# The last layer normalisation moved into the head of the stream stage, with 1/sd multiplied into z

## The chip, the cores and the metric

The kernel runs on one core of a Trainium2 chip. The metric is device time in microseconds for one execution, the median of the runs. A core has five engines with a queue of instructions each: TensorE (PE, with its weight loads as PEld), VectorE (DVE), ScalarE (ACT), GpSimd (POOL) and SyncE (SP), which here issues nearly all DMAs. Engines wait for one another with semaphores only.

## What is computed

Two transformer layers over 32 sequences of 68 tokens with 192 features (T = 2176 tokens). The change touches the last part only: the last normalisation and the product-key feed-forward block behind it.

```python
x = _layernorm(h)                      # mean and variance over 192 features
z = einsum('nd,sdr->nsr', x, P)        # 8 spaces of 16 features: 128 rows
scores = einsum('nsr,smr->nsm', z, C)  # 64 keys in each space
topv, topi = top_k(scores, 4); w = softmax(topv)
h1 = gelu(einsum('nsr,nskrh->nskh', z, W1[topi]) + b1[topi])
yl = einsum('nskh,nskhr->nskr', h1, W2[topi]) + b2[topi]
comb = einsum('nskr,nsk->nsr', yl, w)
out = h + gelu(comb @ G1 + g1b) @ G2 + g2b
```

The kernel computes all 64 small networks of a space for every token and weighs them, with weight zero outside the best four.

## The kernel before

Activations are kept feature-major: hT is [96, 2, 2176], two halves of 96 features on 96 partitions, tokens along the free dimension. Tokens are taken in 8 slices of 272 columns (SL, NSL). The program is a row of stages, each a block of its own in which every engine has a hand-written queue; at the end of a block all engines meet.

**The normalisation stage** (L247 to L344) is called four times; the fourth call (L2220, "ln4_") stands between the spikes stage and the stream stage. GpSimd adds the two halves of hT (L284), TensorE averages them with a [96, 96] operand of 1/192 (L334), VectorE centres into xn (L308), ScalarE squares (L293), VectorE adds the two halves (L304), and TensorE accumulates each slice's variance into its own row of an [8, 272] bank (L326, an operand of 8 columns). TensorE's order is average j, variance j-2. After the last variance ScalarE takes the root (L296) and VectorE the reciprocal (L315) for all tokens at once on 8 rows. Then per slice TensorE spreads row j onto 96 rows (L343, the constant "spread"), and VectorE multiplies xn (L318), in two alternating banks.

**The stream stage** (L1503 to L2146) has a head and a loop. In the head TensorE projects slices of xn to z (project, L1990, 96x128 operands), ScalarE copies z out of PSUM (L1859), TensorE looks up the scores of blocks of 128 tokens against all keys (scores, L2001) and ScalarE copies them (L1792). Three blocks (N0) are done in the head. VectorE finds the maxima (L1906) and marks the best four (L1917), GpSimd subtracts the maximum (difference, L1729 and L1730), ScalarE takes exponentials (L1797, L1798), and VectorE masks, normalises and splits the weights into three bf16 parts (L1925 to L1634, here called a weighing). TensorE flips them (L2007, L2026), ScalarE copies the flips out (L1805 to L1815) and SP stores them to DRAM (L1642, L1644). Beside this z itself is split into three bf16 parts for four quarters of the tokens: cast on ScalarE (L1848), rest on GpSimd (L1739), part on ScalarE (L1854), last on GpSimd (L1745). SP stores the parts (L1683) and reads them back in another layout (moving, L1664). GpSimd also fills rows of the two zmov buffers with ones (L1758). When all three blocks are stored, SP reads the weights of the first tile (weights, L1656), and the loop over five tiles starts, in which each engine goes through 128 steps per tile with the work for later blocks put between at fixed steps.

The orders that matter, in the head before: TensorE projects slice 0, looks up blocks 0 and 1, projects slice 1, looks up block 2, then projects slices 2 to 7 in four banks. GpSimd does the three differences, then rests and lasts. VectorE does maxima and marks of all three blocks, then three weighings. SP stores z parts for all quarters before it stores block 0.

The constant "spread" is loaded in the first stage (L49), with the other constants, behind the pixels and hT.

## Time and profile before

| | us |
|---|---|
| median of 3 runs | 1635.31 (1633.14 to 1637.93) |
| the profiled execution | 1631.51 |
| its span | 1629.7 |
| TensorE busy | 1391.1 (85%) |
| VectorE busy | 793.3 (49%) |
| ScalarE busy | 554.4 (34%) |
| GpSimd busy | 519.0 (32%) |

The span is the time from the first to the last instruction in the trace. Times of rows count from the span's start. Busy shares are over the whole span and mix stages with different limits; the stretch that the change touches is from about 1050 to 1125, some 75 us. "Granted clock" is TensorE's clock as a share of 2.4 GHz: 1.00 or 0.50, and a mean in between when a window holds both.

### The profile page before, as it was taken

Reading aid. Unit: us, or ns where it says so; the run is one execution under the profiler, and the core shown is the slowest. Engines: PE = TensorE matmul, PEld = TensorE weight load, DVE = VectorE, ACT = ScalarE, POOL = GpSimd, SP = SyncE. Lnnn points to the kernel's source line nnn. Section 1 sums busy time; section 2 is a strip of 40 time slices with the busy share of each in tenths; the row PEclk is TensorE's granted clock in tenths of the full one; section 3 lists DMA queues with packets and bytes.
Section 4 is the critical chain, followed back from the end, with each engine's and each line's share of the span. In section 5 each row is a group of like instructions: output and inputs, shape, how many; then the busy total and the mean of one; then the engine's idle time right before and its main releaser. Section 6 shows DMA issues by size and latency. Waiting matters only on the chain. (4 is left out here: it accounts for less than half of the span.)

```text
span 1629.7 us, 25633 instructions
## 1 busy us (share of the span) xinstructions
PE 1391.1 (85%) x9667; PEld 819.7 (50%) x9667; DVE 793.3 (49%) x1928; ACT 554.4 (34%) x928; POOL 519.0 (32%) x594
## 2 busy tenths in 40 slices
PE   1988899999898795999996759875889899898898
PEld 0652577777386684888885235432232332222232
DVE  3333345556456411222221465555857668567575
ACT  0222333342230010111110110034766667666665
POOL 3710000010200475323222130233454544635443
PEclk9985579999599897999998579866989899898999
DMA  9300000000024034444553043016344244252542
GB/s 222 91 1 1 1 2 3 2 3 2 0 68 106 12 103 107 113 98 113 126 132 91 19 79 43 0 52 162 76 99 128 61 129 116 70 148 57 149 100 61
DMA packets 86270, 119.98 MB, mean 74 GB/s; under 512 B 30368, under 2 KB 76304, under 8 KB 84256
## 3 DMA queue, kind: packets, MB, share of 16 engines
q1 hardware_dynamic: 75591, 106.47, 26.4%
q0 software_dynamic: 8192, 6.98, 2.6%
q10 hardware_dynamic: 2364, 4.89, 1.2%
q8 instruction: 78, 1.28, 0.3%
q14 instruction: 45, 0.37, 0.1%
HBM read 100.33 MB, written 17.97 MB: 73 GB/s over the span
## 5 line engine op out<-in xcount | busy, mean ns | idle before, releaser
L1940 DVE TENSOR_TENSOR space<-space,st_p_w 128x448 f32<-128x448 f32 (+1 forms) x480 | 281.6, 606 | 164.9 <-PE st_p_w L2052 124.3
L1826 ACT ACTIVATE space<-st_p_h 128x896 f32<-128x896 f32 (+1 forms) x320 | 275.1, 896 | 163.1 <-PE st_p_h L2039 119.1
L1754 POOL TENSOR_TENSOR space<-space 128x448 f32<-128x448 f32 (+1 forms) x160 | 177.0, 1108 | 251.6 <-PE st_p_c L2078 93.9
L2052 PE MATMUL st_p_w<-st_wts,sel 96*128 96x448 bf16 (+1 forms) x480 | 175.4, 366 | 19.4 <-DVE space L1940 13.9
L2039 PE MATMUL st_p_h<-st_zmov,w1mov 99*128 99x448 bf16 (+1 forms) x640 | 178.9, 362 | 11.5 <-ACT space L1826 9.2
L2078 PE MATMUL st_p_c<-space,st_w 128*32 128x448 f32 (+1 forms) x1280 | 162.0, 568 | 14.2 <-POOL space L1754 13.2
L2052 PEld LDWEIGHTS st_p_w<-st_wts,sel 96*128 96x128 bf16 x480 | 47.0, 98 | 204.5 <-DVE space L1940 158.7
L1182 POOL DMA_INDIRECT y<-ex_yo,index x48 | 72.3, 1506 | 176.8 <-DVE ex_yo L1222 140.6
L1200 ACT ACTIVATE ex_sg<-ex_p_g 128x272 f32<-128x272 f32 x96 | 38.1, 397 | 257.6 <-PE ex_p_u L1255 257.6
L1264 PE MATMUL ex_p_y<-space,ex_hid 128*91 128x192 f32 (+1 forms) x576 | 99.0, 331 | 24.8 <-DVE ex_yo L1222 16.6
L1217 DVE TENSOR_TENSOR ex_hid<-ex_sg,ex_p_u 128x272 f32<-128x272 f32 x96 | 42.1, 438 | 154.0 <-ACT ex_sg L1200 154.0
L1264 PEld LDWEIGHTS ex_p_y<-space,ex_hid 128*91 128x91 f32 (+1 forms) x576 | 91.1, 160 | 30.8 <-DVE ex_yo L1222 16.9
L1255 PE MATMUL ex_p_g<-ex_xT,space 96*128 96x272 f32 x384 | 105.8, 398 | 0.5 <-ACT ex_xT L1193 0.5
L1255 PE MATMUL ex_p_u<-ex_xT,space 96*128 96x272 f32 x384 | 105.3, 397 | 0.0
L2039 PEld LDWEIGHTS st_p_h<-st_zmov,w1mov 99*128 99x128 bf16 x640 | 63.8, 101 | 56.7 <-issue 12.9
L1255 PEld LDWEIGHTS ex_p_u<-ex_xT,space 96*128 96x128 f32 x384 | 74.2, 193 | 15.6
L1255 PEld LDWEIGHTS ex_p_g<-ex_xT,space 96*128 96x128 f32 x384 | 73.6, 193 | 15.2 <-ACT ex_xT L1193 0.8
L516 POOL TENSOR_TENSOR at_fid<-at_fsq 68x68 f32<-68x68 f32 x32 | 10.4, 324 | 202.8 <-ACT at_fsq L548 202.8
L1222 DVE TENSOR_SCALAR ex_yo<-ex_p_y,ex_rows 91x192 f32<-91x192 f32 (+1 forms) x48 | 19.8, 414 | 103.9 <-PE ex_p_y L1264 83.6
L582 ACT ACTIVATE at_prob<-at_p_s 68x816 f32<-68x816 f32 x32 | 27.1, 846 | 113.0 <-PE at_p_s L665 113.0
L656 PE MATMUL at_p_m<-xn,const_w_qk 96*128 96x272 f32 x180 | 58.8, 454 | 0.0
L1172 POOL DMA_INDIRECT ex_rows<-rows,index x48 | 50.5, 1051 | 25.9 <-issue 15.8
(313 smaller groups left out, 2210.0 us busy)
## 6 DMA issues: line engine op xcount, KB each, us to landing
space<-wf SPq DMA_DIRECT2D x128, 224.0 KB, 3.7
space<-in_we_gu SPq DMA_DIRECT2D x16, 1152.0 KB, 7.5
space<-in_we_d SPq DMA_DIRECT2D x16, 576.0 KB, 9.0
space<-wf SPq DMA_DIRECT2D x32, 192.0 KB, 3.4
wt<-st_wT SPq DMA_DIRECT2D x17, 288.0 KB, 2.8
st_wts<-wt SPq DMA_DIRECT2D x24, 168.0 KB, 3.0
w1mov<-w_parts SPq DMA_DIRECT2D x6, 512.0 KB
st_zmov<-z_parts SPq DMA_DIRECT2D x24, 112.0 KB, 4.1
```

The costliest lines, as they stand in the source:

```text
L656: mm = pe.matmul(p_proj[bank], w_qk[:, k, v, c, :], xn[:, k, g * SL:(g + 1) * SL], start=(k == 0), stop=(k == KD - 1))
L1172: pool.indirect_dma_start(out=rows[0:ST[r], e, r, :], out_offset=None, in_=dram["rows"], in_offset=bass.IndirectOffsetOnAxis(ap=index[0:ST ...
L1182: pool.indirect_dma_start(out=dram["y"], in_=yo[e % 2][0:ST[r], r, :], in_offset=None, out_offset=bass.IndirectOffsetOnAxis(ap=index[0:ST[ ...
L1217: dve.tensor_tensor(hid[u][:, f, :], sg[:, f % 2, :], p_u[f % 2][:], ALU.mult).then_inc(s_hid, 1)
L1255: mm = pe.matmul(p[f % 2][:], w_gu[u][:, k, v, unit], xT[u][:, k, :], start=(k == 0), stop=(k == KD - 1))
L1264: mm = pe.matmul(p_y[r % 2][0:ST[r], :], hid[u][:, f, r * SW:r * SW + ST[r]], w_d[u][:, f, :], start=(f == 0), stop=(f == FC - 1))
L1754: pool.tensor_tensor(hw[4 * at % 8][:, 0:width(t)], g[2 * at % 3][:, 0, 0:width(t)], wb[at % 4][:, 0:width(t)], ALU.mult).then_inc(s_hwp, 1)
L1826: act.activation(g[at % 3][:, :, 0:width(t)], p_h[at % 2][:, :, 0:width(t)], ACT.Gelu_apprx_tanh).then_inc(s_g, 1)
L1940: dve.tensor_tensor(hw[at % 8][:, 0:width(t)], g[at // 2 % 3][:, m % 2, 0:width(t)], p_w[(by_dve(quad, x) - 1) % 2][:, 0:width(t)], ALU.mu ...
L2039: mm = pe.matmul(p_h[i % 2][:, y, 0:width(t)], w1mov[:, s, c * 128:(c + 1) * 128], zmov[t % 2][:, s, 0:width(t)], start=True, stop=True)
L2052: pe.matmul(p_w[k % 2][:, 0:width(t)], sel[:, c % 8, :], wts[:, 2 * s + c // 8 - HB, 0:width(t)], start=True, stop=True).then_inc(s_pw, 1)
L2078: mm = pe.matmul(p_c[32 * x:32 * x + 32, 0:width(t)], w2[:, 2 * x + hg, c, :], hw[(4 * at + x) % 8][:, 0:width(t)], start=False, stop=(q = ...
```

## The change

The fourth call of the normalisation stage is removed, and its work becomes the beginning of the stream stage. The centring stays as it was, but xn is no longer multiplied by 1/sd: z is projected from the centred xn, and 1/sd, spread onto 128 rows, is multiplied into z. Projections use two banks instead of four. The averaging operand has 128 columns instead of 96, the variance operand 128 instead of 8 (120 of them zero), so that root and reciprocal have 128 rows, and the spreading operand is [128, 128] for each slice; the constant grows from [8, 8, 96] to [128, 8, 128], and the earlier users take a part of it. GpSimd's additions have four buffers instead of two. The spreads use the banks of p_w[1] and p_c; blocks 0 and 2 share the bank p_l.

The queues of the head are written anew. In full, except for declarations and unchanged helpers:

```diff
-            for j in range(2):
-                pool.memset(zmov[j][96:KZ], 1.0).then_inc(s_ones, 1)
+            pool.memset(mean_w[:], 1.0 / D).then_inc(s_c, 1)
...
+            for j in range(NSL):
+                add_halves(j)
+            pool.memset(zmov[0][96:KZ], 1.0).then_inc(s_ones, 1)
+            pool.memset(zmov[1][96:KZ], 1.0).then_inc(s_ones, 1)
             pool.wait_ge(s_ones, 2)
-            for i in range(N0):
-                difference(i)
-            for c in range(2):
+            rest(0)
+            difference(0)
+            last(0)
+            difference(1)
+            rest(1)
+            difference(2)
+            last(1)
+            for c in range(2, 4):
                 rest(c)
-            for c in range(4):
+            for c in range(2, 4):
                 last(c)
-                if c < 2:
-                    rest(c + 2)
...
+            def square(j):
+                act.wait_ge(s_cen, j + 1)
+                if j >= 2:
+                    act.wait_ge(s_sqs, j - 1)
+                act.activation(sq[j % 2][:], xn[:, :, slices(j)], ACT.Square).then_inc(s_sq, 1)
+            def project_copy(j):
+                act.wait_ge(s_pz, j + 1)
+                act.copy(z[:, slices(j)], p_z[j % 2]).then_inc(s_raw, 1)
             act.copy(ident_b[:], ident[:]).then_inc(s_id, 1)
+            act.wait_ge(s_c, 4)
             for j in range(NSL):
-                act.wait_ge(s_pz, j + 1)
-                act.copy(z[:, j * SL:(j + 1) * SL], p_z[j % 4]).then_inc(s_z, 1)
-                if j < 2:
-                    copy_scores(2 * j)
-                if j == 0:
-                    copy_scores(1)
-                if j in (1, 3):
-                    cast(j // 2)
-            for i in range(N0):
-                exponentials(i)
+                square(j)
+            act.wait_ge(s_var, NSL)
+            act.activation(sd[:], p_var, ACT.Sqrt, bias=eps[:]).then_inc(s_sd, 1)
+            for j in range(3):
+                project_copy(j)
+            copy_scores(0)
+            copy_scores(1)
+            project_copy(3)
+            copy_scores(2)
+            cast(0)
+            exponentials(0)
+            project_copy(4)
+            part(0)
+            exponentials(1)
+            project_copy(5)
+            cast(1)
+            exponentials(2)
+            project_copy(6)
+            project_copy(7)
+            part(1)
             for c in range(2, 4):
                 cast(c)
-            for c in range(4):
+            for c in range(2, 4):
                 part(c)
...
+            def project_scale(j):
+                dve.wait_ge(s_raw, j + 1)
+                dve.wait_ge(s_spr, j + 1)
+                dve.tensor_tensor(z[:, slices(j)], z[:, slices(j)], p_rstd[j % 2], ALU.mult).then_inc(s_z, 1)
+            center(0)
+            for j in range(1, NSL):
+                center(j)
+                squares(dve, j - 1)
+            squares(dve, NSL - 1)
+            dve.wait_ge(s_sd, 1)
+            dve.reciprocal(rstd[:], sd[:]).then_inc(s_rstd, 1)
+            for j in range(3):
+                project_scale(j)
             for i in range(N0):
                 maxima(i)
                 mark(i, 0)
                 mark(i, 1)
-            for i in range(N0):
-                mask(i)
-                normalize(dve, i)
-                first_rest(dve, i)
-                second_rest(dve, i)
+                if i == 0:
+                    project_scale(3)
+            for j in range(4, NSL):
+                project_scale(j)
+            weigh(0)
+            weigh(1)
+            weigh(2)
...
+            def variance(j):
+                pe.wait_ge(s_sqs, j + 1)
+                pe.matmul(p_var, row_w[:, NSL - 1 - j:NSL + 127 - j], sqs[j % 2][:],
+                          start=(j == 0), stop=(j == NSL - 1)).then_inc(s_var, 1)
             def project(j):
-                if j >= 4:
-                    pe.wait_ge(s_z, j - 3)
+                pe.wait_ge(s_cen, j + 1)
+                if j >= 2:
+                    pe.wait_ge(s_raw, j - 1)
...
+            def spread_out(j):
+                pe.wait_ge(s_rstd, 1)
+                if j >= 2:
+                    pe.wait_ge(s_z, j - 1)
+                pe.matmul(p_rstd[j % 2], spread[:, j, :], rstd[:], start=True, stop=True).then_inc(s_spr, 1)
...
+            for j in range(NSL):
+                average(j)
+                if j >= 2:
+                    variance(j - 2)
+            variance(NSL - 2)
+            variance(NSL - 1)
             project(0)
-            for i in range(N0):
-                if i * 128 // SL != (i * 128 + 127) // SL:
-                    project(1)
-                scores(i)
-            for j in range(2, NSL):
-                project(j)
-            pe.wait_ge(s_z, NSL)
+            project(1)
+            spread_out(0)
+            spread_out(1)
+            project(2)
+            scores(0)
+            scores(1)
+            spread_out(2)
+            project(3)
+            scores(2)
+            for j in range(3, NSL):
+                spread_out(j)
+                if j + 1 < NSL:
+                    project(j + 1)
...
-            layernorm_stage(nc, sb, ps, sem, dram, const, hT, xn, "ln4_", spent_later)
...
-    pl["spread"] = np.repeat(np.eye(NSL, dtype=np.float32)[:, :, None], DK, 2)
+    pl["spread"] = np.repeat(np.eye(128, NSL, dtype=np.float32)[:, :, None], 128, 2)
```

The clearing of used semaphores, which the removed stage did on SP, is done on SP at the start of the spikes stage.

## Rows read from the trace of the kernel before

**Rows 1.** Timeline, last normalisation: start us, us, engine, line, operation, tiles [idle before].
```profile
1052.71 3.37 PE L334 MATMUL ln_p_mean<-ln_both,ln_mean_w 96*96 96x272 f32 x6 [3.59 <-POOL ln_both L284]
...
1057.02 1.22 PE L334 MATMUL ln_p_mean<-ln_both,ln_mean_w 96*96 96x272 f32 x2
...
1058.18 1.08 PE L326 MATMUL ln_p_var<-ln_sqs,ln_row_w 96*8 96x272 f32 x2
...
1070.11 0.48 ACT L296 ACTIVATE ln_sd<-ln_p_var,ln_eps 8x272 f32<-8x272 f32 x1 [1.79 <-PE ln_p_var L326]
1070.62 1.84 DVE L315 RECIPROCAL ln_rstd<-ln_sd 8x272 f32<-8x272 f32 x1 [1.83 <-ACT ln_sd L296]
...
1080.76 0.72 DVE L318 TENSOR_TENSOR space<-space,ln_p_rstd 96x544 f32<-96x544 f32 x1 [0.19 <-PE ln_p_rstd L343]
```

**Rows 2.** Timeline of the stream's head, first projections and lookups.
```profile
1081.80 2.15 PE L1990 MATMUL st_p_h<-space,const_w_p 96*128 96x272 f32 x4 [1.08 <-PEq L250]
...
1087.84 1.08 PE L1990 MATMUL st_p_h<-space,const_w_p 96*128 96x272 f32 x4
...
1089.40 1.12 PE L2001 MATMUL st_p_w<-const_keys,st_z 128*128 128x512 f32 x2 [0.48 <-ACT st_z L1859]
```

**Rows 3.** Timeline, weights and flips of the first blocks, to the weight loads.
```profile
1098.54 0.19 DVE L1925 TENSOR_REDUCE st_den<-st_e 128x8 f32<-128x32 f32 x1 [2.68 <-ACT st_e L1798]
...
1110.99 0.17 DVE L1925 TENSOR_REDUCE st_den<-st_e 128x8 f32<-128x32 f32 x1
...
1114.56 1.06 PE L2007 MATMUL st_p_w<-st_ident_b,st_wp 128*96 128x128 bf16 x8 [1.54 <-DVE st_wp L1634]
...
1116.91 1.01 ACT L1805 COPY st_wT<-st_p_w 96x1024 bf16<-96x1024 bf16 x1 [2.94 <-DMA wf<-st_wfT]
...
1121.97 1.31 SPq L1656 DMA_DIRECT2D st_wts<-wt  x3
```

**Rows 4.** Windows: length, busy (count) per engine, granted clock (PEclk), DMA share, GB/s.
```profile
50.00:60.00 10.00, 10.00 (x43) 6.69 (x42) 3.30 (x2) 2.51 (x2) 9.82 (x10) 1.00 0.77 180
960.00:962.00 2.00, 2.00 (x6) 0.79 (x4) 0.55 (x1) 0.00 (x0) 0.00 (x0) 0.66 1.00 379
1056.00:1060.00 4.00, 4.00 (x9) 1.00 (x8) 2.20 (x4) 1.57 (x3) 1.51 (x2) 0.50 0.00 0
```

**Rows 5.** Timeline of the spikes stage, its first matmuls.
```profile
954.42 3.91 PE L1438 MATMUL sk_p_q<-xn,const_sk_w_q 96*96 96x272 f32 x8 [14.81 <-DVE const_sk_w_kv L1378]
```

**Rows 6.** Groups by line, 1050 to 1125: shapes xcount | busy us, mean ns | idle.
```profile
L1758 POOL MEMSET st_zmov<- 3x3584 bf16 x2 | 6.1, 3079 | 18.4 <-POOLq L250 18.4
...
L308 DVE TENSOR_TENSOR space<-hT,ln_p_mean 96x544 f32<-96x544 f32 x8 | 5.7, 718 | 9.9 <-PE ln_p_mean L334 9.9
...
L1739 POOL TENSOR_TENSOR space<-st_z,space 128x544 f32<-128x544 f32 x4 | 5.5, 1382 | 0.3
...
L304 DVE TENSOR_TENSOR ln_sqs<-ln_sq 96x272 f32<-96x272 f32 x8 | 3.6, 451 | 0.4 <-ACT ln_sq L293 0.4
...
L1729 POOL TENSOR_TENSOR st_ex<-st_ex,st_best 128x512 f32<-128x512 f32 x3 | 3.2, 1057 | 5.6 <-DVE st_marks L1917 5.6
...
L1859 ACT COPY st_z<-st_p_h 128x272 f32<-128x272 f32 x8 | 3.1, 385 | 4.2 <-PE st_p_h L1990 4.2
...
L1848 ACT CAST space<-st_z 128x544 bf16<-128x544 f32 x4 | 2.5, 640 | 0.0
...
L1797 ACT ACTIVATE st_ex<-st_ex 128x512 f32<-128x512 f32 x3 | 1.9, 618 | 0.0
...
L1797 ACT ACT_TABLE_LOAD x1 | 1.3, 1283 | 0.0
...
L1792 ACT COPY st_ex<-st_p_w 128x512 f32<-128x512 f32 x2 | 1.2, 585 | 2.1 <-PE st_p_w L2001 2.1
...
L1798 ACT ACTIVATE st_e<-st_e 128x32 f32<-128x32 f32 x3 | 0.6, 213 | 0.0
```

**Rows 7.** DMA issues from 0 to 110: tile<-source, queue, count, KB each.
```profile
const_spread<-in_spread SPq DMA_DIRECT2D x1, 24.0 KB
```

More of the change, by code:

```diff
@@ L342, in _ @@
                     pe.wait_ge(s_xn, j - 1)
-                pe.matmul(p_rstd[j % 2][:], spread[:, j, :], rstd[:],
+                pe.matmul(p_rstd[j % 2][:], spread[0:NSL, j, 0:DK], rstd[:],
                           start=True, stop=True).then_inc(s_spr, 1)
@@ L431, in _ @@
                     pe.wait_ge(s_q, 2 * (j - 1))
-                pe.matmul(p_s[j % 2][:], spread[:, j, 0:N], inv[:],
+                pe.matmul(p_s[j % 2][:], spread[0:NSL, j, 0:N], inv[:],
                           start=True, stop=True).then_inc(s_spr, 1)
@@ L1316, in _ @@
         def _(sp):
+            if spent:
+                sp.sem_clear(spent)
             sp.wait_ge(s_p2, 2)
@@ L1557, in stream_stage @@
         p_l = ps(st, "st_p_l", [128, 512])
-        p_z = [p_h[j // 2][:, j % 2, 0:SL] for j in range(4)]
+        p_z = [p_h[0][:, j, 0:SL] for j in range(2)]
+        p_mean = [p_h[1][:, j, 0:SL] for j in range(2)]
+        p_var = p_c[:, 0:SL]
+        p_rstd = [p_w[1][:, 0:SL], p_c[:, 0:SL]]
+        mean_w = sb(st, "st_mean_w", [DK, 128])
+        row_w = sb(st, "st_row_w", [DK, 128 + NSL - 1])
+        eps = sb(st, "st_eps", [128, 1])
+        both = [sb(st, f"st_both{j}", [DK, SL]) for j in range(4)]
+        sq = [sb(st, f"st_sq{j}", [DK, KD, SL]) for j in range(2)]
+        sqs = [sb(st, f"st_sqs{j}", [DK, SL]) for j in range(2)]
+        sd = sb(st, "st_sd", [128, SL])
+        rstd = sb(st, "st_rstd", [128, SL])
+        spread = const["spread"]
         n = lambda x: sem("st_" + x)
@@ L1567, in stream_stage @@
         s_comb, s_pg, s_gg, s_p2, s_res, s_out = n("comb"), n("pg"), n("gg"), n("p2"), n("res"), n("out")
+        s_c, s_both, s_mean, s_cen, s_sq = n("c"), n("both"), n("mean"), n("cen"), n("sq")
+        s_sqs, s_var, s_sd, s_rstd, s_spr, s_raw = n("sqs"), n("var"), n("sd"), n("rstd"), n("spr"), n("raw")
         block = st.enter_context(nc.Block())
@@ L1588, in bank, with slices @@
         def bank(i):
-            return (p_l, p_w[0], p_w[1])[i] if i < N0 else p_l
+            return p_w[0] if i == 1 else p_l
         def bank_b(i):
             return p_h[i // 2][:, i % 2] if i < N0 else p_l
+        def slices(j):
+            return slice(j * SL, (j + 1) * SL)
         def due(t, m, offset, gap=GAP):
@@ L1666, in moving, with widen @@
                                  ).then_inc(s_zm[t % 2], 16)
-            def spread(t, q):
+            def widen(t, q):
                 at = NQ * t + q
@@ L1697, in _ @@
                     if SPREAD:
-                        spread(t, q)
+                        widen(t, q)
                     if t and q == 2:
@@ L1984, in _, with average @@
         def _(pe):
+            def average(j):
+                if j >= 2:
+                    pe.wait_ge(s_cen, j - 1)
+                pe.wait_ge(s_both, j + 1)
+                pe.matmul(p_mean[j % 2], mean_w[:], both[j % 4][:], start=True, stop=True).then_inc(s_mean, 1)
+            def variance(j):
+                pe.wait_ge(s_sqs, j + 1)
+                pe.matmul(p_var, row_w[:, NSL - 1 - j:NSL + 127 - j], sqs[j % 2][:],
+                          start=(j == 0), stop=(j == NSL - 1)).then_inc(s_var, 1)
             def project(j):
-                if j >= 4:
-                    pe.wait_ge(s_z, j - 3)
+                pe.wait_ge(s_cen, j + 1)
+                if j >= 2:
+                    pe.wait_ge(s_raw, j - 1)
                 for k in range(KD):
-                    mm = pe.matmul(p_z[j % 4], w_p[:, k, :], xn[:, k, j * SL:(j + 1) * SL],
+                    mm = pe.matmul(p_z[j % 2], w_p[:, k, :], xn[:, k, slices(j)],
                                    start=(k == 0), stop=(k == KD - 1))
                 mm.then_inc(s_pz, 1)
+            def spread_out(j):
+                pe.wait_ge(s_rstd, 1)
+                if j >= 2:
+                    pe.wait_ge(s_z, j - 1)
+                pe.matmul(p_rstd[j % 2], spread[:, j, :], rstd[:], start=True, stop=True).then_inc(s_spr, 1)
             def scores(i):
```

36 lines of the change are left out of this document (34 added, 2 removed).

## The prediction

> **What bounds the kernel now.** I read the page first: TensorE is busy for most of the span, but an average says nothing of a change that touches one stretch. So next came the timeline of that stretch, from the end of the spikes stage to the first weight loads of the stream, and then the granted clock by windows and the groups by line. The reader is to see a serial piece of 69 us in which no engine is the bound: each waits for another. It has four parts. (a) The averaging loop of the last normalisation runs from 1052.71 to the square root at 1070.11; it is paced by TensorE, one average (1057.02 to 1058.18) and one variance per slice, 2.16 us together, with TensorE busy all 4.00 us of a window at half clock [rows 1, 4]. (b) Root and reciprocal end at 1072.46, and eight spreads and eight multiplications of xn fill the time to 1081.48 [rows 1]. (c) The stream's stage starts with its first matmul at 1081.80: projections, three lookups, maxima, exponentials; the first weighing (mask, normalise, split) starts at 1098.54 [rows 2, 3]. (d) Three weighings, flips, copies and stores follow until the weight loads are issued at 1121.97 [rows 3]. Behind them stands the long loop over the tiles, which this change leaves as it is: it starts when the weights are there. So what counts is one number, by how much the issue at 1121.97 moves; the rest of the program moves with it.
>
> **Part 1, the averaging loop.** It keeps its 8 averages, 8 variances, centrings, squares and sums. Its two stationary operands grow from 96 and 8 columns to 128. The load ahead of a variance used to be short, and now stands open behind its wait; An average, with 96 columns loaded in the open, takes 1.16 us and a variance, with 8, the other 1.00; so 88 columns cost 0.16, the variance's 120 more 0.2 and the average's 32 more 0.04: 2.40 us per slice at half clock instead of 2.16 [rows 1]. What matters more is the clock. With narrow operands it stayed at 0.50, that is 1.2 GHz, here [rows 4]. In this trace wide fp32 matmuls back to back raise it: the spikes stage starts 96-column matmuls at 954.42 and the window 960 to 962 has a mean of 0.66, so the rise to 2.4 GHz fell at about 961.4, 6.9 us after the start [rows 4, 5]; in the stream four projection matmuls took 2.15 us at 1081.80 and 1.08 at 1087.84, so it rose within 6.0 us [rows 2]. The new loop issues only 96x128 matmuls with hardly a gap, so I take the rise 5.9 us after 1052.71, at 1058.6. By then four averages and two variances are done. From there VectorE is the pace: 0.718 for a centring, 0.451 for a sum and two handovers, 1.27 us per slice [rows 6]. Five slices end at 1064.95; the last square and sum take 0.7, the last variance at full clock 0.75. The root starts at 1066.5, 3.6 us earlier than now.
>
> The Trainium skill, "TensorE: Matmul & The Clock Gate", section "LDWEIGHTS (loading the stationary operand)", says that a weight load takes time by its columns, which speaks against this change: 128 columns instead of 8. By its formula each load grows by 0.1 us, 0.2 per variance and 1.6 us over eight if all of it were in the open at half clock. The trace agrees in kind, and the 0.24 above is of that size; it is outweighed only if the clock rises.
>
> **Part 2, what is removed.** The eight spreads and multiplications of 544 columns (rstd ready at 1072.46, last one ended at 1081.48) go, 9.0 us, and with them one stage boundary of 0.3 [rows 1, 2]. They come back as eight spreads into two PSUM banks and eight multiplications of z, 272 columns of 128 rows, each between half and all of the 0.718 of a 544-column one; I take 0.42 [rows 6]. Root and reciprocal keep their 2.35 us, since they hold as many columns (128 rows instead of 8), and end at 1068.9. Projections 0 and 1 no longer wait for them and fit beneath at full clock, about 1.0 us each [rows 2].
>
> **Part 3, TensorE up to the third lookup.** Its queue holds, in order: spread 0, spread 1, projection 2, lookups 0 and 1, spread 2, projection 3, lookup 2. At full clock a projection is 1.0 (four matmuls in 1.08 with the load), a lookup 0.93 (two in 1.12 with the load), a spread 0.62, half a projection and an open load [rows 2]. Sum: 3 x 0.62 + 2 x 1.0 + 3 x 0.93 = 6.65, so lookup 2 ends at 1075.6. The maxima of block 0 wait, on VectorE, behind the multiplication for slice 2, which waits for spread 2 behind lookup 1: 2 us lost against the earliest start, but not on the path.
>
> **Part 4, the new wait.** What is late next is not VectorE but a single file through ScalarE and GpSimd, which the new order makes, since both are strict queues: copy of lookup 2, cast 0, rest 0, difference 0, exponentials 0 (behind a table load), copy of slice 4, part 0, last 0, difference 1, exponentials 1, copy 5, cast 1, rest 1, difference 2, exponentials 2, copies 6 and 7, and on VectorE the multiplication of slice 7, in whose queue the first weighing stands behind it. Terms [rows 6]: 0.585 + 2 casts 0.64 + 2 rests 1.2 (the mean of 1.38 holds two that were held up) + last 1.25 + 3 differences of 1.06 with a small companion of 0.2 + table 1.28 + 3 exponentials of 0.62 + 0.21 + 4 copies 0.385 + part 0.64 + 0.42 = 15.7, and 17 handovers of 0.04 make 16.4. The maxima and marks of the three blocks lie beside it. The first weighing starts at 1075.6 + 16.4 = 1092.0, which is 6.5 us earlier than 1098.54; half of what parts 1 to 3 won is given back here.
>
> **Part 5, the weighings.** The third takes 3.5 us (1110.99 to 1114.5), but the three together took 16.0, since GpSimd's rests and lasts ran beside the first two: 5.4 us lost in about seven such operations [rows 3]. Now three of these eight are done before, and five remain; I take 3.8 us lost, 14.3 in all, so the flip of block 2 starts at 1106.4 instead of 1114.56. Bounds: 2.5 and 5.4 lost.
>
> **Part 6, the tail.** From that flip to the weight loads went 7.41 us. In it ScalarE's copy waited until 1116.91 for a DMA, the store of block 0, though the eight flips had ended at 1115.62 [rows 3]: 1.3 us. That store stood in SP's queue behind the z stores, which end earlier now (the last GpSimd piece about 8 us after 1092.0, then three issues), so it lands near 1105 and the wait goes. The loads are issued at 1106.4 + 6.1 = 1112.5, 9.5 us earlier.
>
> **Edits at nothing.** SP's clearing of semaphores moves into the spikes stage, where SP has nothing to do before its first wait. The stationary "spread" grows from 24 KB to 512 KB in the first stage [rows 7]; at the 180 GB/s of that time this is 2.7 us, queued behind all that the stage computes with, and from 50 to 60 the DMAs are at a share of 0.77 already while TensorE is busy all 10.00 us with what has arrived [rows 4]. Cover gone, it would cost those 2.7 us. The two fills of zmov with ones, 3.08 us each on GpSimd [rows 6], now run beside the averaging loop. No row shows one beside VectorE: between nothing and both of them, 6.2 us, if they keep VectorE's sums out. I take nothing, since GpSimd's additions beside the same sums raised them by hundredths only, and the whole case is the third rival. The Trainium skill, "SBUF — State Buffer", section "Who interferes with whom", has a lock between a VectorE operation with two SBUF inputs and a GpSimd operation that reads SBUF; a fill reads nothing, so by it this costs nothing, and no run here shows it. The same rule is what part 5 measures.
>
> **Sum.** The profiled execution took 1631.51 us with a span of 1629.7; it gives 1622.0. Against the median of 1635.31, which is 3.8 above it, 1625.8. A difference under 0.3%, 4.9 us, can't be told from none.
>
> **Rivals.** First, the clock rises late, with the projections only, as before. Then the loop runs at 2.40 per slice to 1071.6, projections 0 and 1 take 2.1 each (to 1075.8), and the rise 5.9 us after 1071.6 leaves spreads 0 and 1 slow; lookup 2 ends at 1083.5, 7.9 later than in the forecast: 1.6 us gained, 1633.7. For it speaks that this stretch has always been at half clock [rows 4]; against it, that the matmuls are now as wide as those which raised it elsewhere. Second, the one on the slow side: the clock stays at 1.2 GHz until after the lookups, since each average and each spread waits for another engine. From 1075.8 the work of part 3 takes twice 6.65, lookup 2 ends at 1089.1, 13.5 later than forecast, and the file of part 4 is no shorter: 4.0 us slower than before, 1639.3. It decides when the rise comes later than about 14 us after 1071. Against it: lookups of 1.12 us after 6 us of such work [rows 2]. Third, the fills hold up VectorE's sums: the additions end at about 1059.3, the fills at 1065.5, and only then do two centrings and three sums run, so the root starts at 1069.6: 3.1 later, 1628.9. That the multiplication doesn't happen in the head at all is no case: the order of the queues is written out.
>
> **How the numbers follow.** Forecast 0.75, with its own range of 1621 to 1630.5 (rise one to two us earlier or later, 2 us in parts 4 and 5, and the spread of the runs). First rival 0.11, second 0.07, third 0.07. Faster by over 0.3% is below 1630.4: nearly all of the forecast and two thirds of the third rival, 0.78. Slower is above 1640.2: half of the second, 0.04. The rest, 0.18, is the same. The range goes from 1621 to 1634, taking in the first and third rivals, and leaves out the second and the tails.
>
> **What would show it.** In the profile after: a granted clock of 1.00 within about 8 us after the stage begins (first rival: 0.50 to the end of the loop); the root about 14 us after the first average instead of 17.4; the first weighing about 39 us after the first average instead of 45.8, with VectorE idle for 8 us before it, waiting for ScalarE's copies; weighings of 14 us; no DMA wait ahead of the third copy of flips; weight loads 59.8 us after the first average instead of 69.3. The prediction is wrong if the clock falls back between reciprocal and lookups, if VectorE's sums last until a fill ends, or if the loop over tiles doesn't simply start earlier.

## The result, and the profile after

The changed kernel's median is 1618.96 us, against 1633.9 for the kernel before with as many runs (20 each); the ratio over the runs is 0.9914 (the two medians alone give 0.9909), with a 95% interval of 0.9898 to 0.993, which is 11.4 to 16.7 us less. The forecast was 9.5 us less, 1625.8, in a range from 1621 to 1634: the sign was right, the size too small, and the median lies below the range.

From the page of the changed kernel, the line of busy times and the granted clock in 40 slices:

```profile
PE 1373.3 (85%) x9667; PEld 819.8 (51%) x9667; DVE 789.1 (49%) x1928; ACT 553.6 (34%) x928; POOL 518.7 (32%) x594
...
PEclk9985569999599888999999559976999999899999
```

TensorE's and VectorE's busy times fall by 17.8 and 4.2 us. That says where work went, and nothing of the path. The path is read from the timeline of the changed kernel, from the first average to the weight loads, which answers to [rows 1 to 3]. Columns: start, duration, engine, line, operation, output and inputs, shape, and in brackets the idle time before with what ended it:

```profile
1050.74 3.33 PE L2088 MATMUL st_p_h<-st_both,st_mean_w 96*128 96x272 f32 x6 [3.70 <-POOL st_both L1788]
...
1053.57 0.91 DVE L1661 TENSOR_TENSOR st_sqs<-st_sq 96x272 f32<-96x272 f32 x1
...
1055.60 1.11 PE L2088 MATMUL st_p_h<-st_both,st_mean_w 96*128 96x272 f32 x2
...
1056.50 1.11 PE L2093 MATMUL st_p_c<-st_sqs,st_row_w 96*128 96x272 f32 x2
...
1057.41 1.05 PE L2088 MATMUL st_p_h<-st_both,st_mean_w 96*128 96x272 f32 x2
...
1057.61 3.08 POOL L1798 MEMSET st_zmov<- 3x3584 bf16 x1
...
1059.13 0.43 DVE L1661 TENSOR_TENSOR st_sqs<-st_sq 96x272 f32<-96x272 f32 x1
...
1059.62 0.73 PE L2093 MATMUL st_p_c<-st_sqs,st_row_w 96*128 96x272 f32 x2 [0.25 <-DVE st_sqs L1661]
...
1061.97 0.73 PE L2093 MATMUL st_p_c<-st_sqs,st_row_w 96*128 96x272 f32 x2 [0.18 <-DVE st_sqs L1661]
...
1064.32 2.00 PE L2102 MATMUL st_p_h<-space,const_w_p 96*128 96x272 f32 x8
1064.52 0.49 ACT L1917 ACTIVATE st_sd<-st_p_c,st_eps 128x272 f32<-128x272 f32 x1 [1.29 <-PE st_p_c L2093]
1065.04 1.85 DVE L2044 RECIPROCAL st_rstd<-st_sd 128x272 f32<-128x272 f32 x1 [1.34 <-ACT st_sd L1917]
...
1066.95 0.72 PE L2111 MATMUL st_p_w<-st_rstd,const_spread 128*128 128x272 f32 x2 [0.63 <-DVE st_rstd L2044]
...
1071.98 1.02 PE L2122 MATMUL st_p_l<-const_keys,st_z 128*128 128x512 f32 x2
...
1073.05 0.58 ACT L1836 COPY st_ex<-st_p_l 128x512 f32<-128x512 f32 x1 [0.47 <-PE st_p_l L2122]
...
1073.53 0.65 ACT L1892 CAST space<-st_z 128x544 bf16<-128x544 f32 x1
...
1074.19 1.28 ACT L1841 ACT_TABLE_LOAD   x1
...
1076.78 0.63 ACT L1841 ACTIVATE st_ex<-st_ex 128x512 f32<-128x512 f32 x1 [1.31 <-POOL st_e L1757]
...
1086.03 0.44 DVE L2029 TENSOR_TENSOR st_z<-st_z,st_p_w 128x272 f32<-128x272 f32 x1 [3.66 <-ACT st_z L1910]
...
1086.74 0.18 DVE L1992 TENSOR_REDUCE st_den<-st_e 128x8 f32<-128x32 f32 x1
...
1094.79 0.18 DVE L1992 TENSOR_REDUCE st_den<-st_e 128x8 f32<-128x32 f32 x1
...
1101.67 1.06 PE L2128 MATMUL st_p_l<-st_ident_b,st_wp 128*96 128x128 bf16 x8 [1.50 <-issue]
...
1102.76 1.01 ACT L1849 COPY st_wT<-st_p_l 96x1024 bf16<-96x1024 bf16 x1 [1.64 <-PE st_p_l L2128]
...
1107.83 1.31 SPq L1683 DMA_DIRECT2D st_wts<-wt  x3
```

The windows of the same stretch, which answer to [rows 4] (busy time and count of PE, PEld, DVE, ACT and POOL, then the granted clock, DMA share and GB/s):

```profile
1056.00:1060.00 4.00, 3.75 (x12) 2.56 (x11) 2.60 (x5) 1.31 (x2) 3.15 (x2) 0.72 0.05 14
1060.00:1064.00 4.00, 3.48 (x13) 1.85 (x12) 3.04 (x7) 1.97 (x3) 3.71 (x2) 1.00 0.00 0
...
1072.00:1076.00 4.00, 4.00 (x17) 2.83 (x15) 3.88 (x35) 2.80 (x4) 1.68 (x2) 1.00 0.00 0
```

Counted from the first average on, in us (the forecast's numbers are those of its parts):

| | before | forecast | after |
|---|---|---|---|
| root starts | 17.40 | 13.8 | 13.78 |
| reciprocal ends | 19.75 | 16.2 | 16.15 |
| lookup 2 is copied | 37.85 | 22.9 | 22.31 |
| first weighing | 45.83 | 39.3 | 36.00 |
| flip of block 2 | 61.85 | 53.7 | 50.93 |
| weight loads issued | 69.26 | 59.8 | 57.09 |

The head, from the first average to the weight loads, is 12.2 us shorter, which lies inside the interval of the measured gain. The two profiled spans differ by more, 21.0 us (1629.7 against 1608.7). Of the rest 2.0 lie ahead of the first average and 6.9 behind the weight loads (507.7 us from there to the end against 500.9), in code that the change leaves alone, but for the cleared semaphores and the larger constant ahead.

### The profile page after: what moved, and what is told of

Its sections match the earlier page's. It is cut to its first block and busy times, and to the rows that moved or that the text cites. A ratio compares the mean times of both kernels' runs of the same rounds, so it can differ in the third digit from the quotient of the medians.

```text
span 1608.7 us, 25643 instructions
## 1 busy us (share of the span) xinstructions
PE 1373.3 (85%) x9667; PEld 819.8 (51%) x9667; DVE 789.1 (49%) x1928; ACT 553.6 (34%) x928; POOL 518.7 (32%) x594
## 3 DMA queue, kind: packets, MB, share of 16 engines
q8 instruction: 78, 1.28, 0.3%
## 5 line engine op out<-in xcount | busy, mean ns | idle before, releaser
L2203 PE MATMUL st_p_c<-space,st_w 128*32 128x448 f32 (+1 forms) x1280 | 160.1, 562 | 12.2 <-POOL space L1781 11.2
L1255 PEld LDWEIGHTS ex_p_u<-ex_xT,space 96*128 96x128 f32 x384 | 74.1, 193 | 15.7
```

The source lines that it names most:

```text
L1255: mm = pe.matmul(p[f % 2][:], w_gu[u][:, k, v, unit], xT[u][:, k, :], start=(k == 0), stop=(k == KD - 1))
L2203: mm = pe.matmul(p_c[32 * x:32 * x + 32, 0:width(t)], w2[:, 2 * x + hg, c, :], hw[(4 * at + x) % 8][:, 0:width(t)], start=False, stop=(q = ...
```

## The experiments

All kernels below do the whole computation; only widths of operands or the order of queues differ from the changed kernel or from the one before. A median stands beside that of the kernel before from the same sets of runs.

**1. A second trace of the changed kernel.**

> The changed kernel once more, for a second trace. The head was 12.2 us shorter than before, from first average to weight loads, but the profiled executions differ by 21 us: in the spikes stage (112.1 us to 108.8, from its first fill to the first average of the next normalisation) and in the loop over tiles (507.7 to 500.9), which the change doesn't touch. If those two are chance of one execution, the second trace has the head at 57.1 within 0.5 us, but another spikes stage (about 112) and another loop (503 to 507). If the change shortens the loop, it stays near 501 here too.

Measured: a median of 1617.81 us, ratio 0.9899 (0.9871 to 0.9926). Root 14.59 and weight loads 57.88 us after the first average, the loop 503.8 us, the span 1621.8. The spikes stage took 112.1 us, as in the kernel before, so the 108.8 of the first trace were chance of that execution. The head came out 0.8 longer, outside the 0.5 that I had allowed. The clock rose later, as a window of its trace shows:

```profile
1068.00:1070.00 2.00, 2.00 (x7) 1.50 (x7) 1.34 (x3) 0.66 (x1) 2.00 (x1) 0.64 0.01 4
```

A mean of 0.64 puts the rise at 1069.4, 9.3 us after the first average at 1060.15; in the first trace it was 7.5.

The loop over the tiles took 499.0 to 505.8 us in the other 13 traces of this study, whatever their heads: the changed kernel has 500.9 and 503.8, the new order with narrow operands (2 below) 501.2, and the old order with wide operands (4 below) 502.3. The 507.7 of before is the longest of all, and its only trace. Against a shorter loop as work of the change speaks kernel 4: its median lies 6.7 us below that of before, which is all in its head. So the 6.9 us behind the head in the first pair look like chance of single executions; with one trace of the kernel before this is not shown.

**2. Narrow operands in the new order.**

```diff
-        mean_w = sb(st, "st_mean_w", [DK, 128])
-        row_w = sb(st, "st_row_w", [DK, 128 + NSL - 1])
+        mean_w = sb(st, "st_mean_w", [DK, DK])
+        row_w = sb(st, "st_row_w", [DK, 2 * NSL - 1])
...
-                pe.matmul(p_rstd[j % 2], spread[:, j, :], rstd[:], start=True, stop=True).then_inc(s_spr, 1)
+                pe.matmul(p_rstd[j % 2], spread[0:NSL, j, :], rstd[:], start=True, stop=True).then_inc(s_spr, 1)
```

> The changed kernel with the two operands as narrow as before: 96 columns for the average, 8 for the variance, so root, reciprocal and the spreading operand have 8 rows. The computation is the same. My theory is that the wide operands raise TensorE's clock and so carry a large part of the gain: the averaging loop goes back to 17.4 us from the first average to the root (13.8 with wide operands) at a granted clock of 0.50, projections 0 and 1 run at half clock and end after the reciprocal, and the issue of the first weight loads comes 63 to 65 us after the first average, not 57.1: 6 to 8 us slower than the changed kernel. The rival is that the gain comes from the removed multiplications, the boundary and the order alone: then the loop stays near 14 us whatever the operands, because VectorE paces it, and the head takes 57 to 58 us.

Measured: a median of 1629.45 us, ratio 0.997 (0.9943 to 0.9997). Root at 17.83, weight loads at 67.05. Its timeline and windows:

```profile
1064.73 1.22 PE L2088 MATMUL st_p_h<-st_both,st_mean_w 96*96 96x272 f32 x2
...
1065.89 1.08 PE L2093 MATMUL st_p_c<-st_sqs,st_row_w 96*8 96x272 f32 x2
...
1066.89 1.22 PE L2088 MATMUL st_p_h<-st_both,st_mean_w 96*96 96x272 f32 x2
...
1091.09 1.02 PE L2122 MATMUL st_p_l<-const_keys,st_z 128*128 128x512 f32 x2
...
1072.00:1076.00 4.00, 3.85 (x8) 0.70 (x8) 2.14 (x4) 1.28 (x2) 0.95 (x1) 0.50 0.00 0
...
1084.00:1088.00 4.00, 4.00 (x7) 2.21 (x7) 0.30 (x1) 0.77 (x2) 0.00 (x0) 0.50 0.00 0
1088.00:1092.00 4.00, 4.00 (x10) 1.55 (x8) 1.64 (x14) 1.17 (x3) 0.00 (x0) 0.79 0.00 0
```

The rival that order and removed work alone bring the gain falls: with narrow operands they bring 2.2 us of the head's 12.2, and the head is 10.0 us longer than the changed kernel's. I had expected 63 to 65. The clock stayed at 0.50 through the loop, the first projections and spreads and lookups 0 and 1 (0.50 in the window from 1084); the 0.79 of the next window puts the rise at 1089.7, ahead of lookup 2 at 1091.09. The rows show a second thing, whose size I had missed: an average starts 1.16 us before the next variance and that one 1.00 before the next average, where the changed kernel starts both 0.90 apart at the same half clock (1055.60, 1056.50, 1057.41 above). So the width does two things, and the clock is not the whole of it.

**3. Which width does it.** Three more widths of the variance's operand, beside an average of 128 columns.

```diff
-        p_var = p_c[:, 0:SL]
+        p_var = p_c[0:40, 0:SL]
...
-        row_w = sb(st, "st_row_w", [DK, 128 + NSL - 1])
+        row_w = sb(st, "st_row_w", [DK, 40 + NSL - 1])
```

These are the lines for 40 columns; the others have 8 or 72 in the same places, and root, reciprocal and the spreading operand have as many rows.

> The changed kernel with only the variance's operand narrow (8 columns, so root, reciprocal and the spreading operand have 8 rows); the average's keeps 128 columns. The computation is the same. If the mean width decides about the clock, half of the matmuls being wide is not enough or barely: with averages of 128 columns the loop either stays at 0.50 (root at 17.5 to 18 us after the first average, weight loads at 65 to 67) or rises late. If the average's operand alone carries the clock, the root comes at 13.8 and the loads at about 58.

> The changed kernel with 40 columns in the variance's operand instead of 128 (root, reciprocal and the spreading operand have 40 rows); the average's keeps 128. The computation is the same. The traces show two effects of the width mixed: at half clock an average and a variance of 128 columns start 0.90 us apart with their loads hidden, where 128 beside 8 columns start 1.20 and 1.01 apart with the load in the open; and the clock rises or not. If the load shows because the two operands differ in the part of the array that they take, 40 columns beside 128 still shows it: 2.2 us per slice at half clock. If it shows only because the matmul ahead of it is tiny, 40 columns hide it: 1.8 us. On the clock I expect that 40 columns are too few or barely enough: root between 14.5 and 18.1 us after the first average.

> The same with 72 columns in the variance's operand. If what counts for the open load is whether both operands take the same part of the array, 72 beside 128 columns behaves as 128 beside 128: 1.81 us per slice at half clock, loads hidden. The clock should rise as with 128, root 13.8 to 14.7 us after the first average. If the full 128 columns are needed for either effect, the pace stays at 2.2 us and the root at 17.5 or later.

Measured: one execution each, 1628.6, 1632.84 and 1621.06 us. With 8 columns the root came at 18.10 and the loads at 67.09; with 40 at 18.41, above the 14.5 to 18.1 that I had expected, and 67.31; with 72 at 14.36 and 57.66. With 40 columns, timeline and window:

```profile
1066.39 0.50 PEld L2088 LDWEIGHTS st_p_h<-st_both,st_mean_w 96*128 96x128 f32 x2 [0.85 <-DVE space L2021]
...
1067.59 0.21 PEld L2093 LDWEIGHTS st_p_c<-st_sqs,st_row_w 96*40 96x40 f32 x2 [0.70 <-issue]
...
1068.65 0.50 PEld L2088 LDWEIGHTS st_p_h<-st_both,st_mean_w 96*128 96x128 f32 x2 [0.85 <-DVE space L2021]
...
1071.00:1075.00 4.00, 4.00 (x8) 1.34 (x8) 1.61 (x4) 1.02 (x2) 1.40 (x1) 0.50 0.00 0
```

With 72 columns:

```profile
1065.26 1.11 PE L2093 MATMUL st_p_c<-st_sqs,st_row_w 96*72 96x272 f32 x2
...
1066.17 1.11 PE L2088 MATMUL st_p_h<-st_both,st_mean_w 96*128 96x272 f32 x2
...
1067.07 1.11 PE L2093 MATMUL st_p_c<-st_sqs,st_row_w 96*72 96x272 f32 x2
...
1067.00:1071.00 4.00, 3.75 (x13) 2.27 (x11) 3.07 (x6) 1.58 (x3) 4.00 (x2) 0.79 0.00 2
1071.00:1075.00 4.00, 3.23 (x14) 1.86 (x13) 2.09 (x5) 1.67 (x4) 1.46 (x1) 1.00 0.00 0
```

With 40 columns the load shows in the open (1.20 and 1.06 us apart) and the clock is still 0.50 in the window from 1071; with 72 it is hidden (0.91 and 0.90 apart) and the clock has risen, as with 128. So the 72-column kernel behaves like the one of 128 and the 40-column kernel like the one of 8, though 40 columns are five times as many. That looks like a switch between two kinds of operand, and not like an effect that grows with the width. Rows of the operand show a like thing at full clock: in kernel 2 a spread of 8 rows starts 0.65 us before the projection of 96 rows behind it (1092.04 and 1092.69), in the changed kernel a spread of 128 rows 0.46 before it (1074.22 and 1074.68).

No kernel here separates the two effects: the clock rose in the loop wherever the loads were hidden, and nowhere else. Whether it rose because they were hidden is not shown.

The Trainium skill, "TensorEngine Tiling (Array Packing)", section "Key Properties", says: "Changing tiling mode (not just tile) drains the TensorE". Its section "Available Configurations" has modes of 128, 64 and 32 columns. By that rule 8 and 40 columns beside 96 or 128 would be a change of mode at every matmul, 72 beside 128 none, which is how the five pairs of widths divide (8 beside 96; 8, 40, 72 and 128 beside 128). Which mode an instruction is issued in stands in no row here, so the rule fits and is not shown.

**4. Wide operands in the old order.** One part of the change alone.

```diff
+    MW, RW = (128, 128) if wide else (DK, NSL)
...
-        mean_w = sb(st, name + "mean_w", [DK, DK])
-        row_w = sb(st, name + "row_w", [DK, 2 * NSL - 1])
+        mean_w = sb(st, name + "mean_w", [DK, MW])
+        row_w = sb(st, name + "row_w", [DK, RW + NSL - 1])
...
-            layernorm_stage(nc, sb, ps, sem, dram, const, hT, xn, "ln4_", spent_later)
+            layernorm_stage(nc, sb, ps, sem, dram, const, hT, xn, "ln4_", spent_later, wide=True)
```

> The kernel before with one part of the change: the last normalisation gets the operands of 128 columns and the spreading operand of 128 rows, but stays a stage of its own, in the old order. The computation is the same. By the clock theory the averaging loop takes 13.8 us instead of 17.4, the eight spreads and multiplications 7.4 instead of 9.0 (VectorE paces them), the first projection 1.1 instead of 2.15 and the first lookup 1.1 instead of 2.1, so the weight loads are issued about 62 us after the first average instead of 69.3: 7 us faster than the kernel before, over half of the whole gain. By the rival (order and removed work alone) it stays within 1 us of 69.3.

Measured: a median of 1626.09 us, ratio 0.9958 (0.9935 to 0.9981). Root at 14.32, weight loads at 62.59: 6.7 us, close to the 7 expected. Its median is 6.7 us below that of before too. Its timeline and windows around the reciprocal:

```profile
1075.03 1.85 DVE L317 RECIPROCAL ln_rstd<-ln_sd 128x272 f32<-128x272 f32 x1 [1.40 <-ACT ln_sd L298]
...
1076.94 6.79 PE L345 MATMUL ln_p_rstd<-ln_rstd,const_spread 128*96 128x272 f32 x14 [2.53 <-DVE ln_rstd L317]
...
1072.00:1076.00 4.00, 1.70 (x6) 0.59 (x4) 2.23 (x4) 1.14 (x2) 0.00 (x0) 1.00 0.00 0
1076.00:1080.00 4.00, 3.06 (x7) 1.48 (x8) 2.32 (x3) 0.00 (x0) 0.00 (x0) 0.53 0.00 0
```

The clock had risen (1.00 in the window from 1072), and fell again beneath the reciprocal, which ran from 1075.03 to 1076.88 with TensorE idle for 2.53 us: the spreads from 1076.94 on began at half clock. With the multiplications they took 8.5 us, not the 7.4 expected, against 9.0 before; so this part of the forecast failed and the sum came out near by other terms.

The wide operands alone bring 6.7 us, the order alone 2.2, both together 12.2 and 11.4. Both are more than the sum of 8.9. The rows say where most of the 2.5 to 3.3 us lie. From the end of the reciprocal to the copy of lookup 2 the wide operands save 3.1 us in the old order (18.1 to 15.0) and 5.9 in the new (12.0 to 6.2). In the new order projections lie beneath root and reciprocal, the windows from 1060 to 1076 are all at 1.00, and TensorE's work up to lookup 2 stands in one row behind the reciprocal; in the old order the clock fell there, and VectorE's multiplications of xn stand in between. That this is the reason is my reading, and no kernel took the projections away from there alone.

**5. The single file.** The first weighing goes ahead of slices 6 and 7 in VectorE's queue.

```diff
-            for j in range(4, NSL):
-                project_scale(j)
-            weigh(0)
+            project_scale(4)
+            project_scale(5)
+            weigh(0)
+            project_scale(6)
+            project_scale(7)
```

> The changed kernel with the first weighing moved in VectorE's queue ahead of the multiplications for slices 6 and 7. The computation is the same. In the trace VectorE stands idle for 3.66 us before the multiplication for slice 6 while the exponentials of block 0 have long been there. If that queue order is what holds the first weighing, it starts about 4 us earlier and the flip of block 2 comes 2.5 to 3.5 us earlier, so the weight loads are issued 54 to 55 us after the first average instead of 57.1. The rival is the shared access of VectorE and GpSimd: the earlier weighing meets rest 1 and difference 2 and delays them, so that slices 6 and 7 come later and nothing is won (57 us or more).

Measured: a median of 1617.22 us, ratio 0.9895 (0.9861 to 0.9929). The first weighing starts at 31.53 instead of 36.00, the flip of block 2 at 48.07 and the weight loads at 54.26, 2.8 us earlier than in the changed kernel's first trace, 3.6 than in its second. Timeline:

```profile
1088.74 0.18 DVE L1992 TENSOR_REDUCE st_den<-st_e 128x8 f32<-128x32 f32 x1
...
1094.52 0.18 DVE L1992 TENSOR_REDUCE st_den<-st_e 128x8 f32<-128x32 f32 x1
...
1101.75 0.18 DVE L1992 TENSOR_REDUCE st_den<-st_e 128x8 f32<-128x32 f32 x1
...
1111.47 1.31 SPq L1683 DMA_DIRECT2D st_wts<-wt  x3
```

The first weighing did wait in VectorE's own queue, as the forecast's part 4 said. Of the 4.5 us that it starts earlier, 1.6 are given back: from it to the flip of block 2 it is now 16.5 us instead of 14.9, since the multiplications for slices 6 and 7 stand between the weighings, and GpSimd's last 1 and its rests and lasts of quarters 2 and 3 meet the second (5.78 us from 1088.74 to 1094.52 for the first, 7.23 to 1101.75 for the second). The median can't be told from the changed kernel's: this holds for the head of one trace.

**6. GpSimd held back.** Ahead of its last 1 GpSimd waits until VectorE has ended the three weighings.

```diff
             difference(2)
+            pool.wait_ge(s_r2, N0)
             last(1)
```

> The changed kernel with GpSimd's last 1, rests 2 and 3 and lasts 2 and 3 held until the three weighings are done. The computation is the same. If GpSimd's two-input operations are what stretches the weighings, the three take 10.4 us instead of 14.9 and the last flip comes 46.5 us after the first average instead of 50.9. The weight loads come later all the same, at 59 to 61 instead of 57.1, because ScalarE's copies of the flips stand behind part 3, which then waits for rest 3. If the weighings are slow for another reason (cold code, the first access), the last flip stays at 50.9 or moves later.

Measured: one execution, 1622.43 us. The three weighings and the last flip in its timeline:

```profile
1092.67 0.18 DVE L1993 TENSOR_REDUCE st_den<-st_e 128x8 f32<-128x32 f32 x1
...
1096.02 0.18 DVE L1993 TENSOR_REDUCE st_den<-st_e 128x8 f32<-128x32 f32 x1
...
1102.24 0.55 DVE L1654 TENSOR_TENSOR st_wp<-st_wp 128x384 f32<-128x384 f32 x1
...
1108.15 1.06 PE L2129 MATMUL st_p_l<-st_ident_b,st_wp 128*96 128x128 bf16 x8 [6.75 <-ACT st_wT L1850]
```

From the first reduction at 1092.67 to the end of the last split at 1102.79 they take 10.1 us, against 14.8 in the changed kernel; the first takes 3.35 instead of 8.05 (its next reduction is at 1094.79). So GpSimd's operations cost the changed kernel's weighings 4.7 us, all in the first. My measure of it missed: the last flip came at 52.37, not 46.5, because it waited 6.75 us for a copy of ScalarE, which shares its bank with it and stood behind casts that waited for GpSimd. The loads came at 63.55, later than the 59 to 61 expected, for the same reason.

**7. Wide operands in all four normalisations.**

```diff
+    MW, RW = 128, 128
...
-        mean_w = sb(st, name + "mean_w", [DK, DK])
-        row_w = sb(st, name + "row_w", [DK, 2 * NSL - 1])
+        mean_w = sb(st, name + "mean_w", [DK, MW])
+        row_w = sb(st, name + "row_w", [DK, RW + NSL - 1])
```

Two kernels have this, the second of them with the edit of 5 as well; each has two sets of runs.

> The changed kernel with the wide operands (128 columns for average and variance, 128 rows for root, reciprocal and the spreading operand) in the other three normalisation stages as well. The computation is the same. By the clock theory each of the three averaging loops takes 13.8 instead of 17.4 us and each eight spreads and multiplications 7.4 instead of 9.0: about 5 us each, 15 us in all, and some us more where the next stage's first matmuls find the high clock. If the clock rose in the changed kernel for another reason (the fused stage, the work that follows), these three loops stay at 17.4 us and 0.50, and the time stays within 2 us of the changed kernel.

> The kernel with wide operands in all four normalisations again, for a second trace and a tighter time. The computation is the same. Its first runs lay between 1584 and 1607 us, and the profiled one was the slowest of them, 16 us below the changed kernel's second trace, which is what three loops of 5 us give; the median was 23 us below. If the rest is chance in where the clock rises, the median of more runs is between 1595 and 1604; if something else is won that the slow profile missed, it stays near 1595 and a faster trace shows it outside the normalisation stages.

> The first weighing moved forward and the wide operands in all normalisation stages, together. The computation is the same. The two parts lie in different stages, so their gains should add: 2.8 us for the early weighing to the time of the kernel with wide operands everywhere (1595 us), so about 1592 us, with weight loads 54.3 us after the first average. If they shared a cause, the sum would be less.

> The kernel with wide operands everywhere and the early first weighing again, on the same chip as the one without it. The computation is the same. The head shows 2.8 us less (weight loads 55.1 instead of 57.9 us after the first average); the time should be 3 us below that of the kernel without the early weighing, which is at the edge of what five rounds tell apart.

Measured: wide everywhere 1595.45 and again 1592.68 us (ratios 0.9752, 0.9715 to 0.9789, and 0.9754, 0.9714 to 0.9794); with the early weighing 1593.53 and 1584.82 (0.9745, 0.9709 to 0.9782, and 0.9698, 0.9664 to 0.9732). All beat both kernels, by 23.5 to 34.1 us in the medians against the changed one's 1618.96. In the first normalisation the root came 13.8 us after the first average instead of 17.4, in the traces of wide everywhere and of before. From its first fill to that of the next stage, each of the three normalisations is shorter in the second trace of wide everywhere than in the changed kernel's second: by 4.2, 4.6 and 4.9 us, 13.7 in all, near the 15 that I expected. The medians gain some 10 us more than that. Part of it can lie in the stage behind the first normalisation, where two traces differ. A window of the second trace of wide everywhere, then the same window of the second trace with the early weighing:

```profile
140.00:144.00 4.00, 4.00 (x15) 0.64 (x12) 0.70 (x2) 1.01 (x4) 0.00 (x0) 0.50 0.01 2
```

```profile
140.00:144.00 4.00, 4.00 (x26) 1.04 (x26) 1.65 (x3) 2.34 (x6) 0.00 (x0) 1.00 0.02 4
```

That stage has operands of 8 and 16 columns, most of them 16. In one execution this window ran at 0.50, in the other at 1.00, as did those up to 152, and the stage took 26.7 us instead of 35.4 from its first fill to that of the next. All 13 other traces have 35.4 or 35.5. So narrow operands by themselves do not keep the clock low. The early weighing comes some 900 us later and can't be the reason, so this differs between executions of the same code; the two medians of the last kernel, 8.7 us apart, fit that. How often the high clock is kept is open. In the head the early weighing brings what was expected: weight loads at 55.13 and 55.17 us after the first average instead of 58.02 and 57.98. In the medians it was 1.9 us and 7.9 us less, with intervals that overlap, so there its 2.8 us are not shown.

## Why the prediction was too small

**Part 1, the averaging loop: right in its sum, by errors that cancel.** The root came at 13.78 against 13.8, and that close a hit was luck: in the nine other traces with 72 or 128 columns in this loop it came at 13.76 once and else at 14.32 to 14.68. But the step "2.40 instead of 2.16" failed: the wider loads were not in the open, they vanished behind the matmul ahead, and a slice took 1.81 us at half clock (1055.60 to 1057.41). And the rise came later than the 5.9 us after the start: the window from 1056 has a mean of 0.72, which puts it at 1058.2, 7.5 us after the first average. Behind the rise a slice took 1.17 us (two between the variances at 1059.62 and 1061.97) against the forecast's 1.27. The rule on columns of the Trainium skill, "TensorE: Matmul & The Clock Gate", section "LDWEIGHTS (loading the stationary operand)", would by an estimate from its formula have made the loop 1.6 us longer if the loads lay in the open; the rows show them hidden with 72 and 128 columns and open with 8 and 40, so it was what a load can hide behind, and not its columns, that set the price.

**Parts 2 and 3: right.** Root and reciprocal took 2.37 us (forecast 2.35), a multiplication of z 0.44 (0.42). From the start of the first spread to the end of lookup 2 it took 6.05 us (6.65).

**Part 4, the single file: the term that was mis-sized.** Forecast at 16.4 us, it took 13.69, from 1073.05 to 1086.74. The second trace has 13.69 too. So the mechanism was right and the size too large: the 2.7 us are what the head was missed by. Part 3 came 0.5 earlier and part 5 as much later. The order of the file was as forecast: the durations of its rows add up to 14.4 us, which is the forecast's 15.7 without the table load. Two of its terms failed. The table load of 1.28 us was counted in series; it ran at 1074.19, straight behind cast 0, beneath GpSimd's rest and difference, while the exponentials that need it came at 1076.78. And the "17 handovers of 0.04", 0.7 us in all, have the wrong sign: 13.7 is 0.7 less than the sum of the durations, since instructions overlap. The copy of lookup 2 starts at 1073.05 and lasts 0.58, and the cast behind it starts at 1073.53, 0.10 before the copy's end; only the steps from one engine to another cost something, 0.03 to 0.14 each where ScalarE and GpSimd wait for each other. The table load's 1.3 and the handovers' 1.4 are the 2.7. Where two instructions of one engine follow each other, the sum of durations should have been shortened. Ahead of the first weighing VectorE stood idle for 4.5 us (0.85 before the multiplication of slice 5, 3.66 before that of slice 6), not 8 as forecast.

**Part 5: nearly right.** 14.93 us from the first weighing to the flip against 14.4; the loss to GpSimd was 4.7 us against 3.8, inside the bounds of 2.5 and 5.4. It lay all in the first weighing.

**Part 6: right.** 6.16 us against 6.1; the copy at 1102.76 follows its flip, with no DMA in between.

**The rivals.** The clock rose in the loop, so the first and second did not happen. The narrow operands of 2 come near to them: the clock stayed low past lookup 1, and that head took 67.05 us, close to the first rival's 67.7 and far from the second's 73.3, which would have been slower than before. How wide operands at a low clock would come out no run shows. The third, the fills, is excluded by two rows: a fill ran from 1057.61 to 1060.69 and a sum of VectorE inside it took 0.43 us, while the sum at 1053.57 took 0.91, beside an addition of GpSimd. By the Trainium skill, "SBUF — State Buffer", section "Who interferes with whom", a fill, which reads nothing, leaves the sum alone; the trace agrees. My sentence that additions raise such sums "by hundredths only" is too strong by that row.

**The range.** The median came 6.8 us below the forecast, and the range allowed 4.8. Three things lie in the gap. The 2.7 us of part 4 are the one that was shown. The forecast was set on the median of three runs, 1635.31, and over twenty the kernel before has 1633.9, 1.4 less. And the 20 runs of each give 14.9 us where the head explains 12.2 (11.4 in the second trace; 11.2 to 11.6 in three others with this order and wide operands): the traces place these 2.7 us, or somewhat more, in no stage, and the interval of 11.4 to 16.7 covers them.

## What to carry to other kernels

Before costing a matmul that looks too small to matter, look at what it does to its neighbours. Here an average of 96 or 128 columns in turn with a variance of 8 or 40 had its weight loads in the open and stayed at half clock, and zero columns up to 72 or 128 undid both: 6.7 us in the old order's head, 10.0 in the new order's, and 13.7 more in the traces (24 to 26 in the medians) when done in the other three normalisations. When a queue is rewritten, add up the new file through all engines, take off the overlaps within an engine, and place a table load where its queue lets it start, not where its user stands.

## What the runs showed of the hardware that I had not expected

- At half clock, an average of 128 columns in turn with a variance of 72 or 128 (96 rows, 272 columns of fp32 moved, two passes each) starts 0.90 us apart, weight loads hidden. With a variance of 8 beside 96, or 40 beside 128, the starts are 1.16 and 1.00 or 1.20 and 1.06 us apart, loads in the open.
- In the three kernels with 8 columns and the one with 40 the granted clock stayed at 0.50 through the whole loop; in windows of 4.00 us behind its first one TensorE was busy for 3.85 us and more. In those with 72 and 128 it rose to 1.00 between 7.5 and 10 us after the first average.
- With TensorE idle for 2.53 us beneath root and reciprocal the clock fell from 1.00 to 0.50; with two projections there it stayed at 1.00.
- A stage of mostly 16-column matmuls took 35.4 us at half clock in 13 traces and 26.7 in one, where the windows from 140 to 152 were at 1.00.
- ScalarE's table load ran 2.6 us ahead of the exponentials that need it, while these waited for GpSimd.
